# Depthwise image scaled by the first norm's deviation, moments inside depthwise step one, zero border for the first tile

### Which function is being tuned?

```
for x of shape (16, 512, 64, 64); _gn normalises 32 groups of 16 channels:
f = _gn(x); b = l2norm(bases)
for _ in range(3):
    attention = softmax(f^T b, axis=k)                  # 4096 pixels x 64 bases
    b = l2norm(f @ l1norm(attention))
x = x + b @ attention^T                                 # 512 x 4096
y = _gn(x)
h = prune(relu(bn1(depthwise3x3(y, padding=1) + dw_b)), 4.0)
h = prune(relu(bn2(pointwise(h) + pw_b)), 0.001)
out = x + h
```

### What does the change do?

The image and its taps on VectorE are scaled by the first norm's factor s_at, known long before; the remaining ratio of s_c to s_at goes into the scale of the activation that takes the sums. For the first channel tile the border is zero, written by GpSimd in stage 0, and its share is added to the sums in PSUM by VectorE (`lines`). The sums and squares of the moments are multiplied between the two halves of the first depthwise step. The banks, the order of VectorE's work and the place of the Gram products change with it, and the fillers ahead of the first step go.

```diff
-WARM_IMAGE = 12
...
-    PAIR_BANK = [(0, 6, 4, 2)[q] if q < NR else 6 for q in range(NQ)]
-    PAIR_FREE = [0 if q < NR else 2 if q == NR else q for q in range(NQ)]
+    PAIR_BANK = [(4, 6, 0, 6)[q] if q < NR else 6 for q in range(NQ)]
+    PAIR_FREE = [(0, 0, 0, 2)[q] if q < NR else q for q in range(NQ)]
+    DW_BANK = (4, 2, 0)
+    TURN_BANK = (4, 5, 0, 1)
...
+        edges = sb("edges", [P, 24], F32)
+        edge_taps, edge, rim_n, ratio = edges[:, 0:8], edges[:, 8:16], edges[:, 16:20], edges[:, 20:24]
...
+                if n < NR:
+                    sp.wait_ge(zero_ok, nth(zero_ok, b, 1))
+                else:
+                    sp.wait_ge(rim_ok, nth(rim_ok, b, n - NR + 1))
...
+                    if s == 0:
+                        pool.wait_ge(a_lov, nth(a_lov, b, T))
+                        pool.memset(flat16[:, :, 0:PW + 1], 0.0)
+                        pool.memset(flat16[:, :, (HH + 1) * PW + 1:(HH + 2) * PW], 0.0)
+                        pool.memset(seam16[:, :, 1:HH + 1, :], 0.0).then_inc(zero_ok, 1)
+
+                pool.wait_ge(base_ok, nth(base_ok, b, STAGES))
+                pool.wait_ge(bhi_rest, nth(bhi_rest, b, 1))
+                pool.tensor_tensor(bT[:, 1, P:C], base[:, P:C], bT[:, 0, P:C], ALU.subtract).then_inc(blo_rest, 1)
...
-                    act.wait_ge(c_pow, nth(c_pow, b, 1))
...
-                               ACT.Identity, scale=s_c[:, t:t + 1]).then_inc(ihi_ok, 1)
-                if n == 0:
+                               ACT.Identity, scale=s_at[:, t:t + 1]).then_inc(ihi_ok, 1)
+                if t == 0:
+                    return
+                if n == NR:
                     act.wait_ge(c_rim, nth(c_rim, b, 3))
...
-                               scale=1.0 / TAP_SCALE).then_inc(h32_ok, 1)
+                               scale=ratio[:, t:t + 1]).then_inc(h32_ok, 1)
...
-                    take_gram(b)
                     spread_x(b)
+                    take_attn(b, 1)
...
-                dve.tensor_tensor(rim, mean, s_c, ALU.mult).then_inc(c_rim, 1)
+                dve.tensor_tensor(rim_n, mean, s_c, ALU.mult)
+                dve.scalar_tensor_tensor(ratio, s_c, 1.0 / TAP_SCALE, sd_a, ALU.mult, ALU.mult)
+                dve.tensor_tensor(rim, mean, s_at, ALU.mult).then_inc(c_rim, 1)
...
-                dve.tensor_tensor(c1n, tsum, rim, ALU.mult).then_inc(c_rim, 1)
-                dve.tensor_tensor(tap_v, taps[:, :, 1:9:3], s_c.unsqueeze(2).to_broadcast([P, T, 3]), ALU.mult)
+                dve.tensor_tensor(c1n, tsum, rim_n, ALU.mult).then_inc(c_rim, 1)
+                dve.tensor_scalar(edge, edge_taps, rim[:, 0:1], None, ALU.mult)
...
-                                         s_c[:, t:t + 1], img16[:, 0, top + 1:end + 1, 1:1 + WW],
+                                         s_at[:, t:t + 1], img16[:, 0, top + 1:end + 1, 1:1 + WW],
                                          ALU.mult, ALU.subtract).then_inc(img_ok, 1)
+
+
+            def lines(b, n):
+                acc = dw_ps[n % 3]
+                inner = slice(1 if n == 0 else 0, ROWS - 1 if n == NR - 1 else ROWS)
+                if n in (0, NR - 1):
+                    y = n // (NR - 1)
+                    row = acc[:, y * (ROWS - 1), 1:WW - 1]
+                    ends = acc[:, y * (ROWS - 1), 0:WW:WW - 1]
+                    dve.tensor_scalar(row, row, edge[:, y:y + 1], None, ALU.add)
+                    dve.tensor_tensor(ends, ends, edge[:, 4 + 2 * y:6 + 2 * y], ALU.add)
+                sides = acc[:, inner, 0:WW:WW - 1]
+                dve.tensor_tensor(sides, sides, edge[:, 2:4].unsqueeze(1).to_broadcast([P, inner.stop - inner.start, 2]),
+                                  ALU.add).then_inc(edge_ok, 1)
+                dve.wait_ge(edge_ok, nth(edge_ok, b, n + 1))
...
-                        for g in range(2):
-                            dve.wait_ge(tra_ok, nth(tra_ok, b, g + 1))
-                            dve.tensor_copy(aT[:, g * GRP:(g + 1) * GRP, :],
-                                            tr_ps[g % 2].rearrange("p (i n) -> p i n", n=P)).then_inc(aTv_ok, 1)
+                        take_attn(b, 0)
                     rebase(b, s)
 
+                add_x(b, 0)
+                add_x(b, 1)
+                take_gram(b)
+                image_low(b, 0)
+                add_x(b, 2)
+                add_x(b, 3)
                 gram_product(b)
-                add_x(b, 0)
-                rest_low(b)
-                add_x(b, 1)
+                image_low(b, 1)
                 take_moments(b)
+                image_low(b, 2)
                 variance_c(b)
-                add_x(b, 2)
+                add_x(b, 4)
                 rims_c(b)
-                image_low(b, 0)
-                add_x(b, 3)
-                image_low(b, 1)
                 params_c(b)
-                image_low(b, 2)
-                add_x(b, 4)
-                image_low(b, 3)
 
                 for n in range(T * NR):
...
+            tap0 = taps[:, 0, :].rearrange("p (y x) -> p y x", x=3)
+            dve.tensor_reduce(edge_taps[:, 0:2], tap0[:, 0:3:2, :], AX.X, ALU.add)
+            dve.tensor_reduce(edge_taps[:, 2:4], tap0[:, :, 0:3:2].rearrange("p y x -> p x y"), AX.X, ALU.add)
             dve.tensor_reduce(tsum, taps[:], AX.X, ALU.add).then_inc(taps_ok, 1)
             dve.wait_ge(taps_ok, 4)
+            ends = edge_taps[:, 4:8].rearrange("p (y x) -> p y x", x=2)
+            dve.tensor_tensor(ends, edge_taps[:, 0:2].unsqueeze(2).to_broadcast([P, 2, 2]), tap0[:, 0:3:2, 0:3:2],
+                              ALU.subtract).then_inc(taps_ok, 1)
+            dve.wait_ge(taps_ok, 5)
+            dve.tensor_tensor(ends, ends, edge_taps[:, 2:4].unsqueeze(1).to_broadcast([P, 2, 2]), ALU.add)
...
-            def gram_a(b):
-                for nt in range(NT):
+            def gram_a(b, h):
+                for nt in range(h * NT // 2, (h + 1) * NT // 2):
                     both = a_hl[:, nt].rearrange("p s k -> p (s k)")
                     ins = mm(q_ps, both, both, start=(nt == 0), stop=(nt == NT - 1))
-                ins.then_inc(gram_ok, 1)
+                if h == 1:
+                    ins.then_inc(gram_ok, 1)
...
-                if q == 3:
-                    pe.wait_ge(c_var, nth(c_var, b, 1))
...
-                    ins = mm(o, bT[0:K, 1, t * P:(t + 1) * P], aT[0:K, i:i + 4, :], start=False, stop=True)
+                    ins = mm(o, bT[:, 1, t * P:(t + 1) * P], aT[:, i:i + 4, :], start=False, stop=True)
...
+                if n == 0:
+                    pe.wait_ge(x1_ok, nth(x1_ok, b, 1))
                 if n == 1:
-                    pe.wait_ge(x1_ok, nth(x1_ok, b, 4))
+                    pe.wait_ge(c_var, nth(c_var, b, 1))
                 if n == 2:
                     pe.wait_ge(x1_ok, nth(x1_ok, b, 3))
                 if n >= 3:
                     pe.wait_ge(h32_ok, nth(h32_ok, b, n - 2))
                 k_sw = n % SWAP_SLOTS
-                out = [banks[:, 2 * (n % 3) + h, :].rearrange("p (h w) -> p h w", w=WW) for h in range(2)]
+                out = [banks[:, DW_BANK[n % 3] + h, :].rearrange("p (h w) -> p h w", w=WW) for h in range(2)]
                 here = SIDE_TAPS if MID_TAP in on_vector(n) else SIDE_TAPS + (MID_TAP,)
                 pe.wait_ge(ihi_ok, nth(ihi_ok, b, n + 1))
-                pe.wait_ge(rim_ok, nth(rim_ok, b, n + 1))
+                if n < NR:
+                    pe.wait_ge(zero_ok, nth(zero_ok, b, 1))
+                else:
+                    pe.wait_ge(rim_ok, nth(rim_ok, b, n - NR + 1))
                 pe.wait_ge(sw_hi[k_sw], 32 * swap_use(b, n))
                 for xs in range(2):
+                    if xs == 1 and n == 0:
+                        sum_moments()
+                        square_moments(b)
                     if xs == 1 and n + NR < NQ:
                         recon(b, n + NR)
+                    if xs == 1 and n == 0:
+                        group_moments(b)
                     if xs == 1:
                         pe.wait_ge(img_ok, nth(img_ok, b, n + 1))
...
-                        turn_attn(b, 1)
-                        gram_a(b)
-                        for g in range(2, NG):
+                        for g in range(1, NG):
                             turn_attn(b, g)
+                        gram_a(b, 0)
...
-                cross_moments(b)
-                gram_base(b)
                 pe.wait_ge(blo_ok, nth(blo_ok, b, STAGES))
                 recon(b, 0)
                 recon(b, 1)
-                moments(b)
-                group_moments(b)
+                gram_a(b, 1)
                 recon(b, 2)
                 recon(b, 3)
-                pe.wait_ge(x1_ok, nth(x1_ok, b, 1))
-                keep_warm(WARM_IMAGE, 0)
+                gram_base(b)
+                cross_moments(b)
 
                 for n in range(T * NR):
                     depthwise(b, n)

```

(49 more changed lines are left out.)

### What does the profiler show before the change?

How to read it: one execution, slowest core, us unless ns; L and a number is a source line. 1 busy time by engine, 2 the same in 40 slices (tenths; PEclk the granted TensorE clock), 3 DMA queues, 4 the chain that set the end, 5 groups by cost and what they waited for, 6 DMA issues and landing times.

```text
span 698.9 us, 16752 instructions; the slowest of 8 cores (690.6 to 698.9 us)
## 1 busy us (share of the span) xinstructions
PE 612.2 (88%) x7297; PEld 341.9 (49%) x7297; DVE 456.7 (65%) x672; ACT 365.5 (52%) x533; POOL 175.9 (25%) x126
## 2 busy tenths in 40 slices
PE   0445878989999999999977979899999999999993
PEld 0324864756544445444434774747544444544441
DVE  4789683626568999864668776446368999912333
ACT  0467361212348788756545833222237777785552
POOL 1442113222004454400220411332102454410000
PEclk9965999999999999989988989999989999999997
DMA  8800010004275532703516230001265542103333
GB/s 262 288 0 1 3 64 1 3 2 122 61 171 148 145 90 66 240 1 121 185 56 241 84 101 1 3 1 31 94 187 145 147 117 59 26 1 120 121 121 120
DMA packets 28411, 65.58 MB, mean 94 GB/s; under 512 B 5898, under 2 KB 14130, under 8 KB 26930
## 3 DMA queue, kind: packets, MB, share of 16 engines
q1 hardware_dynamic: 27760, 64.35, 31.1%
q10 hardware_dynamic: 578, 0.15, 0.1%
HBM read 35.82 MB, written 17.83 MB: 77 GB/s over the span
## 4 chain that ended last, share of the span: by engine, by line
PE 67%; DVE 19%; DMA 6%; ACT 4%; issue 2%; POOL 1%; DVEq 0%; SPq 0%; ACTq 0%
PE banks L1369 17%; PE banks L1396 15%; PE banks L1236 8%; PE banks L1271 7%; DVE feat L1007 4%; DMA pad<-x 4%; DVE bn_s L785 3%; PE banks L1278 3%; PE banks L1338 3%; PE banks L1337 3%; DVE banks L979 2%; PE banks L1285 2%; PE banks L1252 2%; DMA y<-feat 1%; DVE small L808 1%
## 5 line engine op out<-in xcount | busy, mean ns | idle before, releaser
L1396 PE MATMUL banks<-pix,w 128*128 128x512 f16 x768 | 174.9, 390 | 0.0
L1371 PE MATMUL banks<-att,diag 64*64 64x512 f16 x648 | 145.3, 377 | 0.0
L1373 PE MATMUL banks<-att,diag 64*64 64x512 f16 x648 | 145.3, 377 | 0.0
L1369 PE MATMUL banks<-pad,diag 64*64 64x512 f16 x648 | 145.2, 377 | 0.0
L1375 PE MATMUL banks<-pad,diag 64*64 64x512 f16 x648 | 145.2, 377 | 0.0
L1396 PEld LDWEIGHTS banks<-pix,w 128*128 128x128 f16 x768 | 76.5, 101 | 93.2 <-issue 10.0
L521 POOL TENSOR_TENSOR pix<-work,pix 128x1024 f16<-128x1024 f32 x32 | 69.0, 2158 | 127.3 <-ACT pix L629 127.3
L1369 PEld LDWEIGHTS banks<-pad,diag 64*64 64x64 f16 x648 | 66.7, 106 | 65.6 <-issue 6.2
L979 DVE SCALAR_TENSOR_TENSOR banks<-feat,small,banks 128x1024 f32<-128x1024 f32 (+1 forms) x72 | 91.4, 1271 | 6.1 <-PE banks L1375 5.0
L639 ACT ACTIVATE att<-banks,c,i 128x512 f32<-128x512 f32 x64 | 49.3, 776 | 62.8 <-PE banks L1396 47.7
L1373 PEld LDWEIGHTS banks<-att,diag 64*64 64x64 f16 x648 | 66.7, 106 | 0.2
(11 more groups left out here) (204 smaller groups left out, 1059.8 us busy)
## 6 DMA issues: line engine op xcount, KB each, us to landing
stage<-x SPq DMA_DIRECT2D x32, 512.0 KB, 5.3
y<-feat SPq DMA_DIRECT2D x64, 256.0 KB, 3.6
att<-pad SPq DMA_DIRECT2D x128, 82.5 KB, 2.3
pad<-x SPq DMA_DIRECT2D x3, 2048.0 KB, 11.7
stage<-x SPq DMA_DIRECT2D x2, 2048.0 KB, 10.4
stage<-x SPq DMA_DIRECT2D x2, 1024.0 KB, 8.1
att<-x SPq DMA_DIRECT2D x1, 2048.0 KB, 21.6
feat<-x SPq DMA_DIRECT2D x1, 2048.0 KB, 21.3
```

The costliest lines, as they stand in the source:

```text
L1369: mm(out[1][0:H], diag[0:H, t % 2, ws, i, 0, :], img16[0:H, xs, r + HR:r + ROWS, dx:dx + WW], start=first, stop=end)
L1371: mm(out[1][H:P], diag[0:H, t % 2, ws, i, 1, :], swap[0:H, k_sw, xs, dy:dy + HR, dx:dx + WW], start=first, stop=end)
L1373: mm(out[0][0:H], diag[H:P, t % 2, ws, i, 1, :], swap[H:P, k_sw, xs, dy:dy + HR, dx:dx + WW], start=first, stop=end)
L1396: ins = mm(pw_ps[n], w16[:, t, ws, u * P:(u + 1) * P], hid[:, j, t, hs, :], start=(t == 0 and ws + hs == 0), stop=(t == T - 1 and ws == 1))
```

### What were the times without the change?

| | us |
|---|---|
| median of 3 runs | 700.84 (700.11 to 701.35) |
| the profiled execution | 700.64 |
| its span on the slowest core (core 5) | 698.9 |
| spans of the 8 cores | 690.6 to 698.9 |
| busy: PE, DVE, ACT, POOL | 612.2 (88%), 456.7 (65%), 365.5 (52%), 175.9 (25%) |

### Did it help?

Faster: a run takes 1.2% less time than it did.

The changed kernel takes 692.72 us against 701.10, medians of four executions each. The undisturbed three took 690.68 to 693.58 us against 700.11 to 701.35, 692.04 against 700.77 in the mean; the ratio is 0.9875, with a 95% interval of 0.9839 to 0.9912. The profiled execution took 693.58 us with a span of 691.8 us on the slowest core, core 1; the other spans lie between 686.1 and 690.1.

What follows compares the result with a forecast made beforehand. TensorE was taken to set the pace between bases and depthwise products. About 3.6 us gained per image, cut to 1.6 to 2 by the clock, 3.5 in all less 0.3 of setup, gave 697.4 us, range 693.2 to 701.2.

Steps and rivals of the forecast that it cites:

- 3.5 less 0.3: Whole kernel: 3.5 us gained over both images after the expected loss to the low clock, less 0.3 us of added setup.
- TensorE bounds the stretch between the last bases and the depthwise products: Between the last update of the bases and the depthwise products, TensorE was said to set the pace.
- The rebuilt stretch gains 3.6 us per image: Last bases to depthwise work: image written earlier, fillers gone, depthwise work from near 511.3; about 3.6 us per image before clock effects.
- 5.3 us of fillers: Ahead of the first depthwise product, second image: 12 filler products bridging a wait go, saving 5.3 us of TensorE.
- 1.9 idle ahead of the split bases: After the last bases: TensorE idle about 1.9 us before the split bases arrive, as half the gram products are deferred.
- 0.4 for the swap: Ahead of the first depthwise product: the image's swap by DMA was said to cost some 0.4 us.
- The low clock takes up to 3.4 us per image back: A clock fall of about 6.7 us on depthwise products costs up to 3.4 us per image; somewhat over an even chance.
- The border additions on VectorE: On each of four tiles: about 0.5 us of VectorE work, run beside TensorE and expected to be absorbed.
- The 0.3 us of added setup: Setup work added by the change, said to take 0.3 us off the gain.
- The reconstruction products regain 0.6 us: In the stretch after the bases: reconstruction products regain about 0.6 us lost to the low clock.

### Why the time fell, and where the prediction was wrong

The main cause of the measured gain is one line that the prediction passed over. The second product of each reconstruction pair (the bases' low part times attention) used 64 rows of the array and now uses all 128. With that line undone the changed kernel took 702.22 us, beside 701.31 for the kernel before; with that line alone in the kernel before it took 688.96 and 691.34 us. The whole change measured 692.72 against 701.10, a gain of 8.4 us (8.7 between the means of undisturbed executions) where 3.5 less 0.3 had been forecast. That the kernel came out faster, as forecast, was luck: the place where the gain was forecast gave none.

**TensorE bounds the stretch between the last bases and the depthwise products.** Right for the kernel before: fillers covered the wait for the image, and in the depthwise stage TensorE ran without a gap, so that each 0.31 us off a step was a gain. Without the fillers TensorE is no longer the bound ahead of the first depthwise product; it waits there for the swap.

**The rebuilt stretch gains 3.6 us per image, with depthwise work beginning near 511.3, about 9.4 us after the bases.** The sum was 5.3 us of fillers, less 1.9 idle ahead of the split bases, less 0.4 for the swap, plus 0.6. The idle time was 1.1 us. The swap was mis-sized: TensorE waited 3.24 to 5.64 us for it, 3.41 on core 5 in the second image, as it had been issued behind two loads of 512 KB, and the first product came 10.7 to 11.1 us after the bases. With the swap issued ahead of the loads it came after 8.4 us. And with the moments and the low clock in it, the first depthwise step grew from 6.0 to 9.8 us, so that the second began 20.6 and 20.8 us after the bases, against 20.6 and 20.5 before. The stretch gained nothing.

**The low clock takes up to 3.4 us per image back, at somewhat over an even chance.** It came on all 16 images and cores: 3.2 to 8.2 us of low clock lay in the first depthwise step, 4.6 us in the median. With the low product on 64 rows again, four images and cores had no low clock there and the step took 8.10 us; less the 0.31 us of the rows that is 7.8. It was 9.8, so the low clock cost about 2 us. The mechanism was right, the chance too low.

**The border additions on VectorE, 0.5 us each, are absorbed.** Right: they took 0.2 to 0.5 us, and the depthwise steps took 5.65 us, as in the kernel that has the 128 rows and no border additions. The 0.3 us of added setup was not seen: the first image's last bases came after 181.1 us before and 180.7 after.

**The reconstruction products regain 0.6 us, and otherwise cost what they did.** This is the step that made the forecast too small: the gain in these products was put at nothing beyond those 0.6 us. Products that alternate between 128 and 64 rows start 0.32 us apart, those on equal rows 0.22. Each change costs 0.10 us, and a depthwise step has 2 of them now and had 5. That is 0.31 us in each of the 11 full steps behind the first, 3.4 us per image, 6.8 us of the 7.4 us by which the mean span of the cores fell. A kernel with 3 changes in a step, the 64-row products kept but placed side by side, took 5.75 us per step, between 5.65 and 5.96, so that the price is that of the change and not of the 64-row product. The trace of before held the sign: the weight loads of the 64-row product had 64 waits put down to "issue", 16.0 us in sum, while the durations (387 ns against 379 after) told little. The Trainium skill, "TensorEngine Tiling (Array Packing)", Key Properties, says that "Changing tiling mode (not just tile) drains the TensorE"; the trace agrees, at 0.10 us each. "TensorE: Matmul & The Clock Gate" of the Trainium skill, Part 2, Step-by-step, says that weights are loaded ahead of running products where the row groups don't conflict or the background buffer is the target; the trace agrees for products on equal rows. It also says there that the time of a weight load goes by its columns and not by its rows; the trace agrees, 93 ns on 64 rows and 98 on 128. What the change of rows costs lies in the start of the load, and not in its duration.

**What stays open.** From the last sum of the first image to the second image's last bases the changed kernel took 207.4 us in the median and the kernel before 210.9, with a spread over the cores of 204.7 to 211.4 before (208.0 and 209.5 in the mean). With the low product on 64 rows again it was 206.3, with the swap ahead of the loads 207.2, and with the 128 rows alone 208.9 in the median of the six cores at the full clock. From the last sum to the end of the first quarter of the pointwise products a core of the kernel before took 16.9, 18.3 or 19.9 us, with 0, 3.4 or 6.8 us of low clock near it, so the place of the low clock goes with a part of the difference; why the rest of the change moves it was not tried. It returns about what the rest of the change loses ahead of the last sum of each image (2.6 and 1.4 us without the rows), which is why the rest comes out at about nothing. With the 128 rows alone the fillers took 2.75 us instead of 5.30, at the full clock instead of the low one; how much of the 10.0 to 12.4 us comes from that was not taken apart.

### What carries over to other kernels?

Read the distance between the starts of products, and the idle time ahead of weight loads, and not only durations: going from all rows to half of them, or back, cost 0.10 us each time here, and padding the product to all rows, where the operands are there anyway, took that off and added nothing that the steps show. Idle time ahead of loads is a sign and no price: after the change the loads of the first tap have 21.7 us of it put down to "issue" on core 5, and the steps are shorter. When work is moved earlier, look at what stands ahead of its DMA in the queue, and at the next transfer behind it. When fillers go, the low clock they hid can fall on what comes next: here it did on all 16 images and cores.

### What did the runs show of the hardware that was not expected?

- A change between 64 and 128 rows costs TensorE about 0.10 us at the full clock: steps of 5.65, 5.75 and 5.96 us with 2, 3 and 5 changes. On dies at the lower clock the same steps took 6.80, 6.91 and 7.11 us.
- An 82.5 KB swap between partitions landed after 3.5 us in the median behind and beside loads of 512 KB (the two transfers of the first swap after 2.7 to 6.7 us over all cores and images), and after 2.1 us ahead of them.
- The low clock in the stretch was shorter with all products on 128 rows: in the kernel before it lasted 6.8 us between the bases and the first depthwise product in the median core, with that line alone 0 to 3.4 us on cores at the full clock.
